# A decoder layer on eight cores: attention in pairs of heads, thirteen tile pairs beside the projection, new places in the feed-forward

## The chip, the cores and the metric

The kernel runs on the eight cores of one Trainium2 chip, 128 query rows on each, with no exchange between them. The metric is the device time of the slowest core in microseconds (us). Before the change the median of three runs was 434.22 us (433.8 to 446.55).

## What is computed

One post-norm decoder layer in float32, cut to what matters here:

```python
x = layernorm(x + attention(x))     # 16 heads of 64, rotary q and k, causal, scores / sqrt(64), then @ Wo
x = layernorm(x + q1 @ q2)          # both fake-quantized: clip(round(t / s + z), 0, 255); q2 is ctx (1024 x 1024)
x = layernorm(x + ffn(x))           # relu(x @ Wg) * (x @ Wu) @ Wd, plus rank-16 terms
# Wg, Wu, Wd (1024 x 2752) are stored as codes: W = NF4[code] * absmax, one absmax for 64 values
```

## The kernel before

**Tiles of codes.** The three feed-forward matrices come as 66 tiles of 128x1024 int32 codes, worked on in 33 pairs ("duos"). Nothing looks NF4 up; a sum of bent lines gives it. ScalarE first writes a bend of the codes into the tile's ring slot (`bend`), and then three terms, one for each step (`term`: PSUM buffer `terms`, one for each parity of the tile). VectorE adds each term, cut at a limit, to the ring slot (`step`). A stage is one step of both tiles of a duo: 3 stages a duo, 99 in all. A term waits for the step before it of the same parity, a step for its term. At last GpSimd multiplies the tile by its scales (`scale`), one duo behind. Code tiles land in 6 buffers, loaded two duos ahead, each as its last reader is done. The ring has 20 slots, and the first 16 tiles (of Wd) are stored to DRAM (`store`) and read back in the feed-forward (`late`).

**Phases.** Each is a block with a barrier behind it. The tables say how many duos run beside each: `A_DUOS` beside the projection, `B_DUOS` beside attention, one in the cross product, the rest in the feed-forward.

- Projection (`projection_phase`): 12 passes of TensorE for q, k and v. Two PSUM halves take turns; pass n waits for the rotation of pass n-2. VectorE rotates the eight q and k passes (`rotate`), and SyncE's queue moves each result into `qT` and `kT` by DMA (`gather`); rotation n waits for gather n-2. ScalarE copies the v passes out (`copy_values`). `RUNS` says after how many stages each pass is taken. SyncE issues everything in the order of due times worked out from `RUNS`: weights of q, k, v (7 slots), codes, scales, stores, gathers.
- Attention (`attention_phase`): 20 turns, a head a turn, heads and stages interleaved in the code of each engine. TensorE: scores, transposes two heads behind, values three behind. VectorE: `row_max`, its negative scale, `1/row_sum`, the normalisation of the 128x512 probabilities, the copy of a finished pair, a clamp of a ctx tile in the turns of `CLAMPS`, and the turn's stage. ScalarE: terms, exponent, copy of the turned probabilities. GpSimd: ctx tiles (scale, then after the clamp round to `ctx_q`), and a duo's scales between. ctx has 2 buffers; SyncE loads tile i when `ctx_done` says i-1, in order with the stores, and behind the last of them x and the output weights from the fourth on. Then TensorE projects with Wo, pair by pair, and after the fourth pair and the last sums the columns of all eight `ctx_q` tiles.
- Cross product, then feed-forward (`ffn_phase`): TensorE does gate and up of chunk c (512 columns, the sixth 256), turns h of chunk c-1 and multiplies chunk c-2 with Wd. `gate_ready`, `ready` and `turned` say behind which stage ScalarE does the relu, VectorE the product and ScalarE the copy of h for each chunk.

## Time and profile before

| | |
|---|---|
| median of 3 runs | 434.22 us |
| the profiled execution | 438.0 us, its slowest core's span 435.8 us |
| spans of the 8 cores | 425.2 to 435.8 us |
| granted TensorE clock, mean over the span | 0.931 to 0.940 |
| busy, slowest core | PE 347.2 us, VectorE (DVE) 323.5, ScalarE (ACT) 294.3, GpSimd (POOL) 184.0 |
| projection | 0 to 151.8 us, 11 duos |
| attention, to the first column sums | 151.8 to 232.4 us, 4 duos |
| rest of attention's block | 232.4 to 245.7 us |
| cross product | 245.7 to 265.1 us, 1 duo |
| feed-forward and last norm | 265.1 to 435.8 us, 17 duos |

Busy shares are means over phases with different limits, so each phase is read by itself. A line of the timeline gives the start, the duration of the merged run, engine, line, operation, and in brackets the idle time ahead of it with what ended it.

### The profile page before, as it was taken

To read this page: it belongs to the slowest core of one execution; us is meant where nothing else is said; L and a number is where in the kernel's file an instruction comes from. 1 tells how busy PE (TensorE), PEld (TensorE's weight loads), DVE (VectorE), ACT (ScalarE), POOL (GpSimd) and SP (SyncE) were. 2 spreads that over 40 slices of the span, in tenths; PEclk is the share of its full clock that TensorE was granted. 3 is DMA by queue.
4 is the path that set the end of the run, shared out by engine and by line. 5 is a ranking of instruction groups with operands and counts; after the bars stand their busy time and mean duration, and the time that the engine had idled before them with its cause. 6 is when DMAs were issued, how large, how long until landed. Compare 5 with 4: busy or idle time off the path is not lost. (4 is left out here: it accounts for less than half of the span.)

```text
span 435.8 us, 3739 instructions; the slowest of 8 cores (425.2 to 435.8 us)
## 1 busy us (share of the span) xinstructions
PE 347.2 (80%) x1088; PEld 174.0 (40%) x1094; DVE 323.5 (74%) x387; ACT 294.3 (68%) x348; POOL 184.0 (42%) x106
## 2 busy tenths in 40 slices
PE   1999499979999847878678355959999979779493
PEld 0345454664444314544443123424444434245161
DVE  0448758898666759799992479887888789788844
ACT  1556347765878738487891143999899999999910
POOL 1032216323444438556850044445654565456520
PEclk9999699989999997899989866988999999999798
DMA  8999995798665589347474335769647465352001
GB/s 240 307 338 290 293 303 194 208 265 289 226 193 185 180 211 341 125 145 234 145 244 168 116 153 136 282 253 362 233 146 298 144 208 185 105 195 96 0 2 48
DMA packets 26644, 88.07 MB, mean 202 GB/s; under 512 B 3712, under 2 KB 4864, under 8 KB 26560
## 3 DMA queue, kind: packets, MB, share of 16 engines
q1 hardware_dynamic: 25472, 83.64, 59.7%
q10 hardware_dynamic: 1152, 4.19, 2.8%
q8 instruction: 9, 0.15, 0.2%
q14 instruction: 11, 0.09, 0.1%
HBM read 76.29 MB, written 8.91 MB: 196 GB/s over the span
## 5 line engine op out<-in xcount | busy, mean ns | idle before, releaser
L225 POOL TENSOR_TENSOR ring<-ring,scale_rows 128x1024 f32<-128x1024 f32 x65 | 153.0, 2375 | 202.2 <-DVE ring L199 141.5
L199 DVE SCALAR_TENSOR_TENSOR ring<-terms,ring 128x1024 f32<-128x1024 f32 x132 | 158.2, 1221 | 44.8 <-ACT terms L183 44.3
L183 ACT ACTIVATE terms<-code 128x1024 f32<-128x1024 int32 x132 | 134.3, 1020 | 33.4 <-DVE ring L199 31.0
L199 DVE SCALAR_TENSOR_TENSOR ring<-terms,code 128x1024 f32<-128x1024 f32 x66 | 78.5, 1216 | 21.1 <-ACT terms L183 20.8
L1003 PE MATMUL gu<-ring,x2T 128*128 128x512 f32 (+1 forms) x192 | 82.1, 582 | 5.7 <-ACT h L1089 2.9
L167 ACT ACTIVATE ring<-code 128x1024 f32<-128x1024 int32 x66 | 68.9, 1043 | 16.9 <-DMA code<-in_codes 16.9
L183 ACT ACTIVATE terms<-ring 128x1024 f32<-128x1024 f32 x66 | 66.3, 1019 | 13.7 <-DVE ring L199 13.4
L393 PE MATMUL qkv_acc<-x_all,w_qkv_slots 128*128 128x512 f32 x128 | 58.5, 619 | 9.9 <-DMA w_qkv_slots<-in_w_qkv 9.9
L1003 PEld LDWEIGHTS gu<-ring,x2T 128*128 128x128 f32 x192 | 37.0, 198 | 49.1 <-issue 42.7
L395 PE MATMUL qkv_acc<-w_qkv_slots,x_all 128*128 128x512 f32 x96 | 41.9, 592 | 0.0
L393 PEld LDWEIGHTS qkv_acc<-x_all,w_qkv_slots 128*128 128x128 f32 x128 | 25.2, 199 | 41.7 <-issue 31.0
L1041 PE MATMUL y_acc<-late,hT 128*128 128x512 f32 x64 | 28.1, 592 | 0.0
L395 PEld LDWEIGHTS qkv_acc<-w_qkv_slots,x_all 128*128 128x128 f32 x96 | 18.2, 190 | 22.5 <-issue 22.5
L643 PE MATMUL out_ps<-col_term,v 128*64 128x128 f32 x128 | 19.3, 310 | 4.1 <-DVE oT L727 4.1
L643 PEld LDWEIGHTS out_ps<-col_term,v 128*64 128x64 f32 x128 | 15.3, 154 | 6.9 <-issue 6.9
L651 PE MATMUL o_acc<-wo_slots,oT 128*128 128x512 f32 x32 | 14.9, 607 | 3.9 <-DMA wo_slots<-in_w_o 3.9
L634 PE MATMUL turned<-ident,x 128*128 128x128 f32 x44 | 7.4, 295 | 13.0 <-ACT col_term L697 11.2
L1041 PEld LDWEIGHTS y_acc<-late,hT 128*128 128x128 f32 x64 | 11.9, 191 | 13.4 <-issue 13.4
L603 POOL TENSOR_SCALAR ctx_raw<-ctx_raw 128x1024 f32<-128x1024 f32 x8 | 8.8, 1101 | 17.5 <-DVE ctx_raw L711 17.5
L691 ACT ACTIVATE x<-o_acc,row_max 128x512 f32<-128x512 f32 x11 | 7.5, 685 | 12.6 <-DVE row_max L732 12.6
L597 POOL TENSOR_SCALAR ctx_raw<-ctx_raw,qc 128x1024 f32<-128x1024 f32 x8 | 9.8, 1236 | 12.5 <-DMA ctx_raw<-in_ctx 12.5
L730 DVE TENSOR_REDUCE row_max<-o_acc 128x1 f32<-128x512 f32 x16 | 10.9, 682 | 4.8 <-remote 3.5
(115 smaller groups left out, 309.9 us busy)
## 6 DMA issues: line engine op xcount, KB each, us to landing
code<-in_codes SPq DMA_DIRECT2D x58, 512.0 KB, 5.4
w_qkv_slots<-in_w_qkv SPq DMA_DIRECT2D x18, 512.0 KB, 8.8
spill<-ring SPq DMA_DIRECT2D x16, 512.0 KB, 7.1
late<-spill SPq DMA_DIRECT2D x16, 512.0 KB, 7.4
scale_rows<-in_scales SPq DMA_DIRECT2D x12, 512.0 KB, 6.4
ctx_raw<-in_ctx SPq DMA_DIRECT2D x8, 512.0 KB, 5.1
wo_slots<-in_w_o SPq DMA_DIRECT2D x8, 512.0 KB, 5.2
code<-in_codes ACTq DMA_DIRECT2D x8, 512.0 KB, 5.9
```

The source lines that it names most:

```text
L167: self.nc.scalar.activation(self.ring[:, p % RING], self.code[:, p % CODES], ACT.Prelu, scale=slope, bias=offset, alpha=below).then_inc(se ...
L183: self.nc.scalar.activation(self.terms[:, p % 2], source, ACT.Prelu, scale=slope, bias=offset, alpha=below).then_inc(self.term_ready, 1)
L199: self.nc.vector.scalar_tensor_tensor(out=acc, in0=self.terms[:, p % 2], scalar=limit, in1=summand, op0=cut, op1=ALU.add).then_inc(self.st ...
L225: self.nc.gpsimd.tensor_tensor(acc, acc, rows, ALU.mult).then_inc(self.weight_ready, 1)
L393: last = nc.tensor.matmul(bank, rows[:, cols], x_all[:, kt], **flags)
L395: last = nc.tensor.matmul(bank, x_all[:, kt, cols], rows, **flags)
L597: nc.gpsimd.tensor_scalar(t, t, qc[:, 5:6], qc[:, 3:4], ALU.mult, ALU.add).then_inc(ctx_scaled, 1)
L643: last = nc.tensor.matmul(out_ps[rows], v[:, j, h * HD:(h + 1) * HD], probT[:, h % 2, j], start=j == 0, stop=j == ST - 1)
L651: last = nc.tensor.matmul(o_acc[:, n], oT[:, p], wo[:, p % WO, n * BANK:(n + 1) * BANK], start=p == 0, stop=p == PAIRS - 1)
L730: nc.vector.tensor_reduce(row_max[:, i:i + 1], score[:, i % 2], AX_X, ALU.max).then_inc(max_done, 1)
L1003: last = nc.tensor.matmul(to, x2T[:, kt], tile[:, k * wide:(k + 1) * wide], start=kt == 0 and m == 0, stop=kt == KT - 1 and m == 1)
L1041: last = nc.tensor.matmul(y_acc[:, i], hT[:, f], tile[:, i * BANK:(i + 1) * BANK], start=f == 0, stop=False)
```

## The change

- **Attention**: 11 turns of a pair of heads. Both heads' scores are matmuls with 64 rows, so `qT` needs no split by a mask (it is gone from GpSimd's end of the projection). The scale moves into the q rotation table, and the maximum is negated as it is taken. Probabilities are not normalised; instead VectorE makes a 128x128 diagonal of `1/row_sum` for each head, and the transpose becomes an ordinary float32 matmul with it. `probT` has two homes. VectorE runs the stage of the turn before, its two steps apart, and clamps behind them. GpSimd scales ctx tiles, then a duo, then rounds.
- **Projection**: 13 duos, attention 3, so 16 are left for the feed-forward. `RUNS` is stretched to 39 stages. At each rotation's stage ScalarE bends up to two tiles ahead. A gather is 8 DMAs of 32 partitions, before 4 of 64.
- **Feed-forward**: new places for relu, product and copy. Before it, in the cross product, bends run as far as the ring allows.

```diff
-A_DUOS = 11
-B_DUOS = 4
+A_DUOS = 13
+B_DUOS = 3
...
+    def bends(self, act, end):
+        while self.next_bend < min(end, TILES):
+            self.bend(act, self.next_bend)
+            self.next_bend += 1
...
-            if (j, p % 2) in ((2, 1), (3, 0)) and duo + 1 < DUOS:
-                self.bend(act, 2 * duo + j)
+            if (j, p % 2) in ((2, 1), (3, 0)):
+                self.bends(act, 2 * duo + j + 1)
...
-RUNS = [3, 3, 1, 1, 4, 4, 1, 1, 3, 4, 4, 4]
+RUNS = [3, 4, 1, 1, 5, 4, 1, 1, 4, 5, 5, 5]
...
-                for e in range(2):
-                    for k in range(2):
-                        sp.dma_start(dst[e * HD:(e + 1) * HD, pair + k, 0:wide],
-                                      rotated[k * HD:(k + 1) * HD, n % 2, e, 0:wide]).then_inc(gathered[n % 2], 16)
+                for k in range(2):
+                    for m in range(2):
+                        for e in range(2):
+                            to, of = m * HD + e * HALF, k * HD + m * HALF
+                            sp.dma_start(dst[to:to + HALF, pair + k, 0:wide],
+                                         rotated[of:of + HALF, n % 2, e, 0:wide]).then_inc(gathered[n % 2], 16)
...
             for stage in range(end_stage):
                 deq.term(act, stage)
+                if stage in rotations:
+                    deq.bends(act, min(deq.next_bend + 2, 2 * (stage // STEPS) + CODES))
...
-        TRANSPOSE, VALUES, COPY_OUT = 2, 3, 4
-        TURNS = HEADS + COPY_OUT
-        CLAMPS = [1, 2, 8, 9, 13, 14, 18, 19]
+        TRANSPOSE, VALUES, COPY_OUT = 1, 2, 3
+        TURNS = PAIRS + COPY_OUT
+        CLAMPS = [1, 2, 4, 5, 6, 7, 9, 10]
...
-            for i in range(2):
-                scale_ctx(i)
-            for i in range(B_DUOS):
-                for tile in range(2 * i - 2, min(2 * i, KT)) if i else ():
-                    round_ctx(tile)
-                deq.on_gpsimd(pool, A_DUOS + i, A_DUOS + i + 1)
-                for tile in range(2 * i, min(2 * i + 2, KT)) if i else ():
-                    scale_ctx(tile)
-            for tile in range(2 * B_DUOS - 2, KT):
-                round_ctx(tile)
+            for k in range(KT // 2):
+                for i in (2 * k, 2 * k + 1):
+                    scale_ctx(i)
+                if k < B_DUOS:
+                    deq.on_gpsimd(pool, A_DUOS + k, A_DUOS + k + 1)
+                for i in (2 * k, 2 * k + 1):
+                    round_ctx(i)
...
+                for m in range(2):
+                    rows = slice(m * HD, (m + 1) * HD)
+                    nc.tensor.matmul(score[:, m], qT[rows, p], kT[rows, p], start=True, stop=False)
...
-                    last = nc.tensor.transpose(turned[:, j], prob(h)[:, j * P:(j + 1) * P], ident[:])
+                    last = nc.tensor.matmul(turned[:, j], prob(h)[:, j * P:(j + 1) * P], diag[:, h % 3],
+                                            start=True, stop=True)
...
+                work = [(stage, parity) for stage in stages_at(i - 1) for parity in range(2)] if i else []
+                for m, h in enumerate(range(2 * i, min(2 * i + 2, HEADS))):
                     dve.wait_ge(exp_done, h + 1)
                     nc.vector.reciprocal(row_sum[:, h:h + 1], row_sum[:, h:h + 1]).then_inc(inv_done, 1)
                     dve.wait_ge(inv_done, h + 1)
-                    nc.vector.tensor_scalar(prob(h), prob(h), row_sum[:, h:h + 1], None, ALU.mult
-                                            ).then_inc(norm_done, 1)
+                    wait(dve, turned_done, h - 2)
+                    nc.vector.tensor_scalar(diag[:, h % 3], ident[:], row_sum[:, h:h + 1], None, ALU.mult
+                                            ).then_inc(diag_done, 1)
+                    if m == 0 and work:
+                        deq.step(dve, work[0][0], (work.pop(0)[1],))
+                for stage, parity in work:
+                    deq.step(dve, stage, (parity,))
+                for tile in range(KT):
+                    if CLAMPS[tile] == i:
+                        clamp(tile)
...
+            deq.bends(act, min(2 * EARLY + 4, RING + SPILL))
             for stage in range(FIRST, EARLY * STEPS):
                 deq.term(act, stage)
...
-        gate_ready = [EARLY * STEPS + n for n in (4, 11, 20, 29, 38, 45)]
-        ready = [EARLY * STEPS + n for n in (7, 14, 22, 31, 40, 47)]
-        turned = [EARLY * STEPS + n for n in (8, 17, 25, 35, 42, 49)]
+        gate_ready = [EARLY * STEPS + n for n in (4, 10, 17, 25, 33, 39)]
+        ready = [EARLY * STEPS + n for n in (5, 12, 20, 27, 35, 40)]
+        turned = [EARLY * STEPS + n for n in (7, 15, 22, 30, 37, 42)]
```

GpSimd in attention, from its first instruction there: L597 scales two ctx tiles, L225 is a duo's scales, L603 with L605 rounds a tile. Before:

```order
L597 TENSOR_SCALAR ctx_raw<-ctx_raw,qc 128x1024 x2
L225 TENSOR_TENSOR ring<-ring,scale_rows 128x1024 x2
L603 TENSOR_SCALAR ctx_raw<-ctx_raw 128x1024
L605 TENSOR_SCALAR ctx_q<-ctx_raw 128x1024
L603 TENSOR_SCALAR ctx_raw<-ctx_raw 128x1024
L605 TENSOR_SCALAR ctx_q<-ctx_raw 128x1024
L225 TENSOR_TENSOR ring<-ring,scale_rows 128x1024 x2
L597 TENSOR_SCALAR ctx_raw<-ctx_raw,qc 128x1024 x2
```

And of the change (L593, L230, L599 and L601 are the same four):

```order
L593 TENSOR_SCALAR ctx_raw<-ctx_raw,qc 128x1024 x2
L230 TENSOR_TENSOR ring<-ring,scale_rows 128x1024 x2
L599 TENSOR_SCALAR ctx_raw<-ctx_raw 128x1024
L601 TENSOR_SCALAR ctx_q<-ctx_raw 128x1024
L599 TENSOR_SCALAR ctx_raw<-ctx_raw 128x1024
L601 TENSOR_SCALAR ctx_q<-ctx_raw 128x1024
L593 TENSOR_SCALAR ctx_raw<-ctx_raw,qc 128x1024 x2
L230 TENSOR_TENSOR ring<-ring,scale_rows 128x1024 x2
```

The second duo's scales stood ahead of the next two ctx tiles and now stand behind them: the rounding that frees their buffers is behind a duo.

VectorE in attention, one head before (L730 maximum, L732 its scale, L737 reciprocal, L739 normalisation, L711 clamp, L199 the stage's two steps):

```order
L730 TENSOR_REDUCE row_max<-o_acc 128x1
L732 TENSOR_SCALAR row_max<-row_max 128x1
L737 RECIPROCAL row_sum<-row_sum 128x1
L739 TENSOR_SCALAR mask<-mask,row_sum 128x512
L199 SCALAR_TENSOR_TENSOR ring<-terms,ring 128x1024 x2
```

And a turn of two heads now (turn 4):

```order
L742 COPY oT<-out_ps 128x128
L745 TENSOR_REDUCE row_max<-o_acc 128x1 x2
L751 RECIPROCAL row_sum<-row_sum 128x1
L754 TENSOR_SCALAR diag<-ident,row_sum 128x128
L204 SCALAR_TENSOR_TENSOR ring<-terms,ring 128x1024
L751 RECIPROCAL row_sum<-row_sum 128x1
L754 TENSOR_SCALAR diag<-ident,row_sum 128x128
L204 SCALAR_TENSOR_TENSOR ring<-terms,ring 128x1024
L726 TENSOR_SCALAR ctx_raw<-ctx_raw 128x1024
```

The steps stand between and behind the diagonals, and the clamp, which stood ahead of the steps, is last.

## Rows read from the trace of the kernel before

**Rows 1.** Windows: length, busy us (instructions) of PE, PEld, DVE, ACT, POOL; clock; DMA
```profile
0.00:151.80 151.80, 131.09 (x384) 66.97 (x384) 101.34 (x114) 93.70 (x99) 50.85 (x37) 0.97 0.82 252
151.80:232.40 80.60, 56.86 (x253) 33.06 (x259) 68.63 (x112) 55.77 (x86) 46.45 (x32) 0.92 0.66 209
232.40:245.70 13.30, 10.46 (x31) 4.29 (x30) 1.50 (x2) 0.00 (x0) 0.00 (x0) 1.00 0.24 80
270.80:417.00 146.20, 125.88 (x348) 58.76 (x348) 124.25 (x109) 134.28 (x145) 76.09 (x33) 0.95 0.55 190
```

**Rows 2.** Timeline of DVE in the projection: steps, and rotations 3 and 4
```profile
60.55 0.29 DVE L416 TENSOR_TENSOR v<-qkv_acc,cos_sin_q 128x128 f32<-128x128 f32 x1 [5.09 <-DMA kT<-v]
...
69.68 1.22 DVE L199 SCALAR_TENSOR_TENSOR ring<-terms,ring 128x1024 f32<-128x1024 f32 x1 [0.67 <-ACT terms L183]
...
72.71 0.68 DVE L416 TENSOR_TENSOR v<-qkv_acc,cos_sin_k 128x512 f32<-128x512 f32 x1
...
76.74 2.34 DVE L199 SCALAR_TENSOR_TENSOR ring<-terms,code 128x1024 f32<-128x1024 f32 x2
...
111.28 2.35 DVE L199 SCALAR_TENSOR_TENSOR ring<-terms,code 128x1024 f32<-128x1024 f32 x2 [2.23 <-ACT terms L183]
...
119.66 2.46 DVE L199 SCALAR_TENSOR_TENSOR ring<-terms,code 128x1024 f32<-128x1024 f32 x2
```

**Rows 3.** Timeline of SyncE's queue: the first gather's issue
```profile
35.05 2.53 SPq L306 DMA_DIRECT2D kT<-v  x4
```

**Rows 4.** Timeline of PE in the projection: q passes, first and last v pass
```profile
40.60 1.05 PE L391 MATMUL qkv_acc<-x_own,w_qkv_slots 128*128 128x128 f32 x8
...
49.74 3.38 PE L391 MATMUL qkv_acc<-x_own,w_qkv_slots 128*128 128x128 f32 x16 [6.30 <-DMA w_qkv_slots<-in_w_qkv]
...
95.31 10.46 PE L395 MATMUL qkv_acc<-w_qkv_slots,x_all 128*128 128x512 f32 x24
...
139.94 10.46 PE L395 MATMUL qkv_acc<-w_qkv_slots,x_all 128*128 128x512 f32 x24
```

**Rows 5.** Groups by line: count, busy us, mean ns, idle before them and releaser
```profile
L442 ACT ACTIVATE v<-qkv_acc 128x512 f32<-128x512 f32 x8 | 4.3, 594 | 6.3 <-PE qkv_acc L395 6.3
L739 DVE TENSOR_SCALAR x<-x,row_sum 128x512 f32<-128x512 f32 x11 | 9.8, 892 | 0.4
```

**Rows 6.** The same view, POOL's work on ctx tiles
```profile
L597 POOL TENSOR_SCALAR ctx_raw<-ctx_raw,qc 128x1024 f32<-128x1024 f32 x8 | 9.8, 1236 | 12.5 <-DMA ctx_raw<-in_ctx 12.5
L603 POOL TENSOR_SCALAR ctx_raw<-ctx_raw 128x1024 f32<-128x1024 f32 x8 | 8.8, 1101 | 17.5 <-DVE ctx_raw L711 17.5
```

**Rows 7.** Timeline in attention: two scale operations of POOL, VectorE's operations beside them
```profile
161.93 4.84 POOL L225 TENSOR_TENSOR ring<-ring,scale_rows 128x1024 f32<-128x1024 f32 x2
...
164.47 2.84 DVE L711 TENSOR_SCALAR ctx_raw<-ctx_raw 128x1024 f32<-128x1024 f32 x1
...
171.84 0.49 DVE L739 TENSOR_SCALAR x<-x,row_sum 128x512 f32<-128x512 f32 x1
```

**Rows 8.** DMA issues of ctx: count, KB each, median us from issue to landing
```profile
ctx_raw<-in_ctx SPq DMA_DIRECT2D x8, 512.0 KB, 5.1
```

**Rows 9.** Timeline of PE in attention: four transposes of one head
```profile
156.11 0.60 PE L634 MATMUL turned<-ident,x 128*128 128x128 f32 x4
```

**Rows 10.** Timeline late in the feed-forward: the sixth chunk, last step, last matmuls
```profile
384.63 1.97 PE L1003 MATMUL gu<-ring,x2T 128*128 128x256 f32 x8 [1.84 <-POOL ring L225]
...
392.80 1.03 ACT L183 ACTIVATE terms<-ring 128x1024 f32<-128x1024 f32 x1 [0.40 <-DVE ring L199]
...
395.29 2.36 DVE L199 SCALAR_TENSOR_TENSOR ring<-terms,ring 128x1024 f32<-128x1024 f32 x2 [0.21 <-ACT terms L183]
...
397.12 0.70 PE L1017 MATMUL gu<-gu_lora_b,gu_lora_t 32*128 32x256 f32 x4
...
417.01 2.35 DVE L218 TENSOR_TENSOR ring<-ring,scale_rows 128x1024 f32<-128x1024 f32 x1
...
427.85 1.12 PE L1078 MATMUL y_acc<-d_lora_b,d_lora_t 64*128 64x512 f32 x2
```

More of the change, by code:

```diff
@@ L174, in term @@
         slope, offset, below, _, _ = TERMS[j - 1]
-        if stage == 0:
-            self.bend(act, 0)
-            self.bend(act, 1)
-        for p in (2 * duo, 2 * duo + 1):
+        self.bends(act, 2 * duo + 2)
+        for p in (2 * duo + k for k in parity):
             if j == 1:
@@ L192, in step @@
         _, _, _, limit, cut = TERMS[j - 1]
-        for p in (2 * duo, 2 * duo + 1):
+        for p in (2 * duo + k for k in parity):
             acc = self.ring[:, p % RING]
@@ L635, in transpose, with values @@
                 last.then_inc(turned_done, 1)
-            def values(h):
-                pe.wait_ge(turned_copied, h + 1)
-                if h % 2 == 0:
-                    wait(pe, out_copied, h // 2)
-                rows = slice(h % 2 * HD, (h % 2 + 1) * HD)
+            def values(p):
+                pe.wait_ge(turned_copied, 2 * p + 2)
+                wait(pe, out_copied, p)
                 for j in range(ST):
-                    last = nc.tensor.matmul(out_ps[rows], v[:, j, h * HD:(h + 1) * HD], probT[:, h % 2, j],
-                                            start=j == 0, stop=j == ST - 1)
+                    for m in range(2):
+                        h = 2 * p + m
+                        last = nc.tensor.matmul(out_ps[m * HD:(m + 1) * HD], v[:, j, h * HD:(h + 1) * HD],
+                                                probT[p % 2][:, m, j], start=j == 0, stop=j == ST - 1)
@@ new lines, in copy_turned @@
+            def copy_turned(h):
+                act.wait_ge(turned_done, h + 1)
+                wait(act, pv_done, h // 2 - 1)
+                nc.scalar.activation(probT[h // 2 % 2][:, h % 2], turned[:], ACT.Copy).then_inc(turned_copied, 1)
+            for i in range(TURNS):
+                turned_pair = i - TRANSPOSE if 0 <= i - TRANSPOSE < PAIRS else None
+                if i < PAIRS:
+                    exponent(2 * i)
+                if turned_pair is not None:
+                    copy_turned(2 * turned_pair)
+                if i < PAIRS:
+                    exponent(2 * i + 1)
+                work = [(stage, parity) for stage in stages_at(i) for parity in range(2)]
+                for k, (stage, parity) in enumerate(work or [(None, 0)]):
+                    if stage is not None:
+                        deq.term(act, stage, (parity,))
+                        if stage % STEPS == 1 and parity == 1:
+                            deq.load_codes(act, stage // STEPS + 2)
+                    if k == 0 and turned_pair is not None:
+                        copy_turned(2 * turned_pair + 1)
```

128 lines of the change are left out of this document (50 added, 78 removed).

## The prediction

> **What bounds the kernel now.** I read the windows by phase first, then VectorE's and ScalarE's timelines, then SyncE's, GpSimd's and TensorE's where those two wait. No engine is the bound alone. In the feed-forward ScalarE is busy for 134.3 of 146.2 us [rows 1]: the pipeline of terms and steps sets the pace, 17 pairs of tiles. The last pair has no bends and takes about 7.1 us (six steps of 1.18, half of the 2.35), which leaves (146.2 - 7.1) / 16 = 8.7 us for each of the others. In the projection a stage without a bend is VectorE's 2.35 us for two steps; each bend that ScalarE puts between two terms leaves VectorE idle for 0.67, so a pair with its two bends takes 119.66 - 111.28 = 8.4 us [rows 2]. A k rotation stops the steps for 76.74 - 72.71 = 4.0 us, in which ScalarE has nothing to do. TensorE's v passes run unbroken from 95.3 to 150.4 us, and ScalarE's copies wait 6.3 us for them [rows 4, 5]: the end of the projection is TensorE's, with the pipeline 5 us of waits behind it. In attention VectorE is busy 68.6 of 80.6 us and GpSimd 46.5 [rows 1].
>
> The sum is made against the profiled execution, 438.0 us (span 435.8). The median of the runs shown is 434.2; I carry the difference over to it.
>
> **Projection: +5.4 us.** Six more stages at 2.35 are +14.1. Of some 24 bends behind the first pair, 13 (two at stages 3, 7, 9, 14, 18 and 19, one at 8) now lie under rotations; before, about 20 cost VectorE their 0.67, now 11: -5.9 [rows 2]. The code tiles they read must have landed; for those at stage 9 the load is issued only after stage 8, but rotation 3 waited 5.1 us for its gather anyway [rows 2], which covers it. With more to do, the pipeline no longer waits for v passes: of the 6.3 us [rows 5] in four copies the last one's, about 1.4, had no step behind it, so -4.9. A gather's issue took 2.5 us for four DMAs [rows 3]; eight take 5, and what stands behind them in the queue (weights, codes) comes 2.5 later. I take this as hidden but once: rotation 7 starts about 6 us after rotation 5 ends, its gather of k is issued over 5 and lands 3 later, +2.1. Bounds for the gathers: 0, if all are hidden, and 8 x 2.5 = 20, if none is. I stay near the low end, since only one of eight rotations waited for one before. 14.1 - 5.9 - 4.9 + 2.1 = +5.4. TensorE's v passes start 2 later and take the same 55.1, so it ends at 152.5, ahead of the steps at 155.7: VectorE and ScalarE become the bound here. GpSimd's split of q had ended before the phase did, and its loss gains nothing.
>
> **Attention to the first column sums: -9.5 us, now set by GpSimd and ctx.** VectorE's work falls: three stages fewer (7.1), normalisation (16 of 0.9 on the mean, 14 us [rows 5], a third of it blocked time) against a diagonal a quarter as wide, no scaling of the maximum. The turn with a stage is two maxima 1.3, two reciprocals and diagonals 0.9, two steps 2.35, copy and clamp 0.8, a wait for the exponent of about 0.5, blocked time about 0.5: 6.2 us, without a stage 4. Five and three of them: 43 us, and two short turns behind them: TensorE could project from about 50 us after the start. But the column sums need all ctx tiles. From the start of the phase:
>
> - tiles 0 and 1 are scaled by 10.1 us, where the duo's scales start [rows 7], which end at 15.0; rounding (1.1 for each half, 2.2 a tile [rows 6]) is done at 20, behind the clamp in turn 2;
> - the reload takes 5.1 [rows 8] and the scaling 1.2, to 26.4. The next duo's scales wait for its last step in turn 4 (its second at 30.2) and end at 32.6; tile 3 is clamped at the end of turn 5, 39.2, and rounded by 41.4;
> - reload and scaling to 47.7. The third duo's scales wait for turn 8 (51 to 52) and end at 55.8, two roundings at 60.2;
> - reload to 65.3, scaling 66.5, clamp and two roundings: 71.
>
> In the order before, a duo's scales hid the reload; now it stands bare three times. The clamps, last in their turns, also meet GpSimd's first scale operation: a VectorE operation of this kind that starts beside one is done only after it (the clamp at 164.47 took 2.84 us, to just behind the second scale operation's end at 166.77, where one with GpSimd idle takes 0.49) [rows 7]. Column sums at 71 instead of 232.4 - 151.8 = 80.6: -9.6, -9.5 with a little for the barrier. TensorE, whose first four output pairs would be through near 60 by 2 to 2.5 us each (held once more at 65, as the fourth output weight is loaded behind the last ctx tiles), waits 8 to 10 us. Bounds: 62, if turns cost nothing and only GpSimd's work and the loads count; 80, if every load and scaling takes the 10.1 us of the first two in place of 6.3. The stretch after stays at 13.3 [rows 1]: the waits for output weights go (-2), but after the idle time the clock falls; after 6.3 idle us sixteen records took 3.38 us, against 1.05 for eight before [rows 4]: +2.
>
> The transposes: four took 0.60 us, 0.15 each, in place of which stands a float32 matmul of 128x128, eight records in 1.05 for four: 0.26 at most [rows 4, 9]. Over 64 that is +7 us of TensorE, which has some 10 to wait anyway. The Trainium skill, TensorE: Matmul & The Clock Gate, section Terms, calls the transpose mode "4× faster for FP32". By that each would take 0.60 and the sum would be that of rival 4; the row of an ordinary float32 matmul of that size bears out 1.7 times.
>
> **Cross product: 0.** One bend moves ahead of two terms there, where ScalarE waits on both sides.
>
> **Feed-forward: -8.0 us.** One pair fewer: -8.7. The places of chunks 0 to 4 cost no wait by the same timeline. The sixth chunk's do: TensorE starts it when GpSimd hands over its pair (384.63), and is at its low-rank matmul, which the relu waits for, at 397.12, of which 0.7 was a wait that goes. The relu stood seven stages behind that pair's last stage and now stands four behind, at 392.80 + 1.03 = 393.8; ScalarE waits 3. VectorE's product, one stage on (395.29 + 2.36), waits for TensorE's up part, 3.7 us on at 400.8: 3.2 in all, +3.2. In exchange the tail shrinks: from the last step's end at 417.0 to the last matmul's at 429.0 took 12.0 us, since TensorE still had chunk 5 turned, its low-rank part and four tiles to do. Now only two tiles are left at that point: scale 2.35, then eight half-tile records and two low-rank products, some at the low clock since TensorE was idle before, 9.5 in all: -2.5 [rows 10]. -8.7 + 3.2 - 2.5 = -8.0. Bounds: -11 (no wait, warm clock) and -4 (both twice as bad).
>
> **Sum**: 5.4 - 9.5 - 8.0 = -12.1: 425.9 for such an execution, **422** for the median.
>
> **Rivals.**
>
> 1. The ctx chain does not bind: reloads land early and turns are short, TensorE reaches the column sums first, at 62 after the start. -9.5 becomes -18.5: 413. For it: GpSimd is busy only 46 of 80 us. Against: its waits are in series with VectorE's turns. Chance 0.22.
> 2. Bending ahead does nothing: ScalarE stands at a code tile not yet landed, or VectorE stands at gathers while it bends. The change then does not do there what it says. -5.9 goes: 428; with attention 4 worse, 432. For it: DMA is busy 0.82 of the projection. Chance 0.18.
> 3. Slower: SyncE's queue. Eight more DMAs for each pair of gathers, and steps that need the code or weight tile behind them. If each of eight gathers costs its extra 2.5 us, 20 less the 2.1 counted: +5.8 against before, 440. It decides from 14 us of waits for gathers, codes and weights beyond today's. For it: the 5.1 us wait of rotation 3. Against: the seven others did not wait for one. Chance 0.07.
> 4. The diagonal matmul takes four times the transpose, 0.60: +22 us of TensorE over eight turns, which then take 9 us, the column sums come at 86 and not 71: 437. Against: the row of that shape. Chance 0.03.
>
> The forecast has 0.50, from 417 to 429. The range, 8 in 10: 411 (rival 1 with the better half of the feed-forward's bounds) to 433 (rival 2's worse case). A measurement of this kernel can tell about 2% from no change: 425.5 and 442.9. Faster by more: 0.36 of the forecast's 0.50, and rival 1: 0.58. Within: 0.14, rivals 2 and 4 and most of 3: 0.37. Slower: 0.05.
>
> **What would show it.** Projection: last step at 153 to 159 us, stages under rotations followed by steps of 2.35 with no 0.67, copies of v without a wait. Attention: TensorE idle 6 to 12 us in all ahead of the column sums, released by GpSimd's ctx operation; VectorE idle at its last two clamps behind the scaling of ctx. Feed-forward: 16 pairs at 8.7, one wait of 3 us at the sixth chunk's relu or product, 9 to 10 us from last step to last matmul. Rotations waiting over 5 us each for gathers would make it rival 3; diagonal matmuls of 0.6 us, rival 4. If the pace of 8.7 itself moved, the whole sum would be wrong.

## The result: 447.4 us, slower by 2.9%

The changed kernel takes 447.37 us (median of four runs, 445.68 to 448.07) where the kernel before takes 434.85 on the same chip: a ratio of 1.029, 95% interval 1.025 to 1.034. (In some executions the cores of one die show a lower granted clock than the others and the time is some per cent longer; the ratios here and below leave those out.) The forecast was 422, with a range from 411 to 433. Its profiled execution took 445.68 us, with a span of 443.9 on core 3.

The table gives each phase as the mean over the eight cores of a profiled execution, with lowest and highest core in brackets. The marks are the end of VectorE's last step in the projection, the start of TensorE's first column sums, the end of its second column sums, the start of the first transpose of x in the feed-forward, the end of the last step, the end of the last matmul, and the end of the execution.

| us | before | after | forecast | measured |
|---|---|---|---|---|
| projection, to its last step | 149.4 (146.8-151.4) | 161.7 (158.8-164.1) | +5.4 | +12.3 |
| attention, to the first column sums | 77.0 (74.6-82.0) | 77.0 (74.5-80.1) | -9.5 | 0.0 |
| column sums to column sums | 11.2 | 11.6 | 0 | +0.4 |
| to the feed-forward | 20.3 | 20.5 | 0 | +0.2 |
| feed-forward steps | 151.8 | 152.1 | -5.5 | +0.3 |
| tail, last step to last matmul | 12.2 | 9.8 | -2.5 | -2.4 |
| span | 428.7 | 439.5 | | +10.8 |

The first thing to see is in the column of before: its slowest core, the one whose rows the forecast used, spent 82.0 us on attention; the other seven spent 74.6 to 77.4.

The phases of after on its slowest core, in the view of [rows 1] (length; busy us and instructions of PE, PEld, DVE, ACT and POOL; granted clock; DMA share; GB/s):

```profile
0.00:163.50 163.50, 132.94 (x384) 69.53 (x384) 113.25 (x126) 110.24 (x115) 57.26 (x31) 0.93 0.86 263
163.50:240.90 77.40, 51.94 (x321) 31.82 (x322) 55.38 (x87) 45.58 (x75) 40.75 (x30) 0.85 0.58 190
273.00:426.20 153.20, 137.46 (x386) 65.78 (x386) 122.21 (x110) 130.21 (x143) 76.09 (x33) 0.95 0.56 181
```

VectorE's work in attention did fall, to 55.4 us, and the phase is no shorter. In the feed-forward ScalarE is busy for 130.2 of 153.2 us with one pair fewer than before: it stands still for longer.

**Projection.** SyncE's queue, then ScalarE, then VectorE, around rotations 2 and 3, and rotation 7 (start, duration, instruction, count, and in brackets the idle time before it with its releaser):

```profile
48.65 5.00 SPq L311 DMA_DIRECT2D kT<-v  x8
56.37 0.91 SPq L134 DMA_DIRECT2D code<-in_codes  x2
```
```profile
54.00 1.06 ACT L174 ACTIVATE ring<-code 128x1024 f32<-128x1024 int32 x1 [5.99 <-DMA code<-in_codes]
65.87 2.24 ACT L174 ACTIVATE ring<-code 128x1024 f32<-128x1024 int32 x2 [6.11 <-DMA code<-in_codes]
```
```profile
56.01 2.36 DVE L204 SCALAR_TENSOR_TENSOR ring<-terms,ring 128x1024 f32<-128x1024 f32 x2 [2.08 <-ACT terms L188]
60.85 0.29 DVE L413 TENSOR_TENSOR v<-qkv_acc,cos_sin_q 128x128 f32<-128x128 f32 x1 [2.49 <-DMA kT<-v]
69.06 4.67 DVE L204 SCALAR_TENSOR_TENSOR ring<-terms,ring 128x1024 f32<-128x1024 f32 x4 [4.46 <-ACT terms L188]
108.34 0.29 DVE L413 TENSOR_TENSOR v<-qkv_acc,cos_sin_q 128x128 f32<-128x128 f32 x1 [6.54 <-DMA kT<-v]
```

ScalarE wants to bend two tiles ahead of their time and stands at codes that have not landed; those of its second wait SyncE issued at 56.37. VectorE, which should find its next terms ready behind the rotation, waits 2.1 and 4.5 us for them. In four steps without a bend between them (69.06) the 0.67 is gone, as forecast.

**Attention.** GpSimd from its reloads of ctx on (not every line), a diagonal and a clamp of VectorE, and TensorE's end:

```profile
193.36 1.20 POOL L593 TENSOR_SCALAR ctx_raw<-ctx_raw,qc 128x1024 f32<-128x1024 f32 x1 [5.99 <-DMA ctx_raw<-in_ctx]
198.17 2.73 POOL L230 TENSOR_TENSOR ring<-ring,scale_rows 128x1024 f32<-128x1024 f32 x1 [1.30 <-DVE ring L204]
211.71 1.19 POOL L593 TENSOR_SCALAR ctx_raw<-ctx_raw,qc 128x1024 f32<-128x1024 f32 x1 [3.42 <-DMA ctx_raw<-in_ctx]
217.64 4.67 POOL L230 TENSOR_TENSOR ring<-ring,scale_rows 128x1024 f32<-128x1024 f32 x2 [4.74 <-DVE ring L204]
231.72 1.19 POOL L593 TENSOR_SCALAR ctx_raw<-ctx_raw,qc 128x1024 f32<-128x1024 f32 x1 [5.12 <-DMA ctx_raw<-in_ctx]
234.73 1.20 POOL L593 TENSOR_SCALAR ctx_raw<-ctx_raw,qc 128x1024 f32<-128x1024 f32 x1 [1.81 <-DMA ctx_raw<-in_ctx]
239.47 1.04 POOL L601 TENSOR_SCALAR ctx_q<-ctx_raw 128x1024 bf16<-128x1024 f32 x1
```
```profile
194.47 2.49 DVE L754 TENSOR_SCALAR diag<-ident,row_sum 128x128 f32<-128x128 f32 x1
232.95 0.69 DVE L726 TENSOR_SCALAR ctx_raw<-ctx_raw 128x1024 f32<-128x1024 f32 x1 [8.56 <-POOL ctx_raw L593]
```
```profile
223.29 5.42 PE L649 MATMUL o_acc<-wo_slots,oT 128*128 128x512 f32 x12
237.35 3.75 PE L649 MATMUL o_acc<-wo_slots,oT 128*128 128x512 f32 x4 [8.64 <-DMA wo_slots<-in_w_o]
240.89 1.95 PE L658 MATMUL turned<-ctx_q,mask_b 128*128 128x512 bf16 x8
```

This is the chain of the forecast: bare reloads, then the clamp behind the scaling. Two chains end together, though. The ctx tiles are done at 240.5 (239.47 + 1.04), and TensorE comes from its fourth output pair at the same moment; its wait of 8.6 us was ended by that pair's weight, not by GpSimd as the forecast had it. The weight's load stands behind the last ctx tiles in SyncE's queue.

**Late feed-forward**, to be held against [rows 10]: ScalarE, TensorE, VectorE.

```profile
392.42 0.60 ACT L1118 ACTIVATE hT<-gu 128x512 f32<-128x512 f32 x1 [2.89 <-PE gu L1055]
399.91 0.47 ACT L1112 ACTIVATE h<-gu,gate_rate 128x256 f32<-128x256 f32 x1 [1.71 <-PE gu L1040]
411.87 0.39 ACT L1118 ACTIVATE hT<-gu 128x256 f32<-128x256 f32 x1 [3.47 <-PE gu L1055]
```
```profile
385.32 6.58 PE L1026 MATMUL gu<-ring,x2T 128*128 128x256 f32 x16 [4.41 <-POOL ring L230]
407.97 3.48 PE L1064 MATMUL y_acc<-ring,hT 128*128 128x512 f32 x4 [4.44 <-POOL ring L230]
411.24 0.59 PE L1055 MATMUL gu<-ident,h 128*128 128x128 f32 x2
```
```profile
401.33 2.35 DVE L204 SCALAR_TENSOR_TENSOR ring<-terms,ring 128x1024 f32<-128x1024 f32 x2 [1.88 <-ACT terms L188]
413.21 2.36 DVE L204 SCALAR_TENSOR_TENSOR ring<-terms,ring 128x1024 f32<-128x1024 f32 x2 [3.54 <-ACT terms L188]
```

Three waits of ScalarE, 8.1 us together, in place of the one of 3 that was forecast. The longest has a cause in TensorE's order: it turns the sixth chunk (411.24) behind a down tile that waits 4.44 us for GpSimd, and ScalarE's copy of it stands ahead of the terms.

### The profile page after: what moved, and what is told of

It is laid out like the page before. It is cut to its first block and busy times, and to the rows that moved or that the text cites. A ratio compares the mean times of both kernels' runs of the same rounds, so it can differ in the third digit from the quotient of the medians.

```text
span 443.9 us, 3889 instructions; the slowest of 8 cores (434.8 to 443.9 us)
## 1 busy us (share of the span) xinstructions
PE 348.6 (79%) x1158; PEld 176.7 (40%) x1158; DVE 318.2 (72%) x371; ACT 296.1 (67%) x348; POOL 180.0 (41%) x96
## 3 DMA queue, kind: packets, MB, share of 16 engines
q1 hardware_dynamic: 26272, 84.69, 60.2%
## 5 line engine op out<-in xcount | busy, mean ns | idle before, releaser
L230 POOL TENSOR_TENSOR ring<-ring,scale_rows 128x1024 f32<-128x1024 f32 x65 | 152.6, 2369 | 210.8 <-DVE ring L204 154.8
L204 DVE SCALAR_TENSOR_TENSOR ring<-terms,ring 128x1024 f32<-128x1024 f32 x132 | 157.8, 1220 | 54.9 <-ACT terms L188 54.5
L1026 PE MATMUL gu<-ring,x2T 128*128 128x512 f32 (+1 forms) x192 | 83.2, 590 | 6.1 <-POOL ring L230 5.4
L390 PE MATMUL qkv_acc<-x_all,w_qkv_slots 128*128 128x512 f32 x128 | 57.4, 609 | 11.0 <-DMA w_qkv_slots<-in_w_qkv 11.0
L1026 PEld LDWEIGHTS gu<-ring,x2T 128*128 128x128 f32 x192 | 38.0, 204 | 49.5 <-issue 40.9
L649 PE MATMUL o_acc<-wo_slots,oT 128*128 128x512 f32 x32 | 16.4, 660 | 9.5 <-DMA wo_slots<-in_w_o 9.5
L1064 PE MATMUL y_acc<-ring,hT 128*128 128x512 f32 x24 | 15.8, 787 | 9.4 <-POOL ring L230 9.4
L388 PE MATMUL qkv_acc<-x_own,w_qkv_slots 128*128 128x128 f32 x64 | 11.4, 345 | 13.5 <-DMA w_qkv_slots<-in_w_qkv 13.5
L593 POOL TENSOR_SCALAR ctx_raw<-ctx_raw,qc 128x1024 f32<-128x1024 f32 x8 | 9.6, 1195 | 29.1 <-DMA ctx_raw<-in_ctx 29.0
L620 PE MATMUL o_acc<-kT,qT 64*128 64x512 f32 x32 | 10.9, 764 | 8.6 <-PEq L256 6.7
L631 PE MATMUL turned<-diag,x 128*128 128x128 f32 x88 | 12.7, 289 | 6.0 <-ACT col_term L694 3.9
L1064 PEld LDWEIGHTS y_acc<-late,hT 128*128 128x128 f32 x64 | 11.9, 191 | 13.4 <-issue 13.4
L388 PEld LDWEIGHTS qkv_acc<-x_own,w_qkv_slots 128*128 128x128 f32 x64 | 10.7, 255 | 14.4 <-DMA w_qkv_slots<-in_w_qkv 13.9
```

What stands on the lines that cost most here:

```text
L204: self.nc.vector.scalar_tensor_tensor(out=acc, in0=self.terms[:, p % 2], scalar=limit, in1=summand, op0=cut, op1=ALU.add).then_inc(self.st ...
L230: self.nc.gpsimd.tensor_tensor(acc, acc, rows, ALU.mult).then_inc(self.weight_ready, 1)
L388: last = nc.tensor.matmul(bank[:, 0:T], rows[:, cols], x_own[:, kt], **flags)
L390: last = nc.tensor.matmul(bank, rows[:, cols], x_all[:, kt], **flags)
L620: nc.tensor.matmul(score[:, m], qT[rows, p], kT[rows, p], start=True, stop=False)
L631: last = nc.tensor.matmul(turned[:, j], prob(h)[:, j * P:(j + 1) * P], diag[:, h % 3], start=True, stop=True)
```

## The experiments

They ran on other chips than the first, and there TensorE was mostly granted a lower clock in the v passes, so each run is compared with the kernel before, or the changed one, beside it, and every edit is read in its own phase (means over eight cores of one profiled execution, as above). In the control run of the changed kernel core 1 still had the full clock in the v passes and core 2 had 0.81 (min, median, max ns of one; first and last start; the row of a core each):

```profile
L392 PE MATMUL qkv_acc<-w_qkv_slots,x_all x96: 592/592/595, 94.4 to 148.9; 128*128 128x512 f32 x96
```
```profile
L392 PE MATMUL qkv_acc<-w_qkv_slots,x_all x96: 698/698/702, 96.4 to 163.0; 128*128 128x512 f32 x96
```

The v passes take 67.4 us instead of 55.1, TensorE ends the projection, and what the steps lose ahead of it is hidden.

| run | median us | before beside it | ratio, 95% interval |
|---|---|---|---|
| e1_ffn_late | 450.6 | 455.1 | 0.988, 0.981-0.995 |
| e2_no_bends | 458.4 | 455.1 | 1.004, 1.000-1.008 |
| e4_limit4 | 459.2 | 455.1 | - |
| c_after | 459.1 | 452.2 | - |
| m1_limit_order_turn | 439.1 | 452.2 | 0.955, 0.943-0.966 |
| m2_nobends_wo_turn | 451.5 | 452.2 | 1.002, 0.995-1.008 |
| b_best | 441.6 | 455.1 | 0.970, 0.965-0.975 |
| b_split12_4 | 440.5 | 455.1 | - |
| b_split12_3 | 447.9 | 455.1 | 0.982, 0.978-0.987 |
| z_after | 459.9 | 454.8 | - |
| z_best | 441.0 | 454.8 | - |

A dash means that there is no ratio; phases are then read from cores, not from the median. e3_gather4, m3_gather4_noscale and the runs whose names begin with v leave work out or compute other numbers with the same work, so they are not in the table and only their phases are read.

### Feed-forward: the places

```diff
-gate_ready (.., 25, 33, 39)  ready (.., 27, 35, 40)  turned (.., 30, 37, 42)
+gate_ready (.., 26, 35, 42)  ready (.., 28, 37, 44)  turned (.., 32, 39, 46)
```

> The changed kernel, with the places of feed-forward chunks 3, 4 and 5 put back to those before the change, three stages earlier for the missing pair (relu 26, 35, 42; product 28, 37, 44; turned copy 32, 39, 46). Theory A (the late places cost waits): the last four pairs of the changed kernel took 7.8 us longer than before, with waits of ScalarE of 2.9 for the turned h of chunk 4, 1.7 for the relu's gate part and 3.5 for the turned h of chunk 5. These waits go, the tail from the last step to the last matmul grows from 10.9 back to 12: the feed-forward falls by 6 to 7 us, from 170.9 to about 164, the kernel from 447 to 441. Theory B (TensorE or GpSimd binds the late feed-forward whatever the places): the waits move to the tail and the gain is under 2 us.

On the two cores with a clock of 0.87, steps of 144.3 us instead of 152.1; the other six, at 0.82, were held by TensorE at 152 to 154 (on core 0 it was busy for 154.2 of the 160 us from 280 on, on core 4, at 144.3, for 141.5). The tail grew to 12.4. Theory A holds where TensorE has the clock for it: the places cost 7.8 us of steps. The tail has its row in core 5 of this run:

```profile
404.06 0.70 PE L1055 MATMUL gu<-ident,h 128*128 128x128 f32 x2 [6.20 <-DVE h L1147]
```

TensorE waits 6.2 us for the sixth chunk's product, which is now two stages later than it need be. One stage earlier for the sixth chunk (relu 41, product 43, copy 45; in m1_limit_order_turn, v_nobends, b_best) keeps the steps at 144.2 and gives a tail of 7.6 to 8.1 on all cores of z_best.

The turn of the sixth chunk ahead of the down tile, in m2_nobends_wo_turn at the changed kernel's places, gave 148.7 us of steps (148.3 to 149.9), 3.5 less than the control, the size of the 3.47 at 411.87. With later places it does nothing for the steps, and the tail is longer with it: 10.2 in m1_limit_order_turn, against 8.9 in v_nobends without.

### Projection: three edits under a TensorE at 0.81

```diff
-                if stage in rotations:
-                    deq.bends(act, min(deq.next_bend + 2, 2 * (stage // STEPS) + CODES))
```

> The changed kernel without the bends ahead of their time under the rotations of the projection; each bend stands between two terms again, as before the change. Theory A, the forecast's: the 13 bends moved saved 5.9 us, so the projection grows by about 6, from 164.1 to 170. Theory B, the forecast's second rival: ScalarE's waits for codes (32.0 us in the changed kernel, 16.9 before) eat what they save; the two waits of 6.0 for codes issued only after stage 8 go, VectorE's waits of 2.1 and 4.5 behind them too, and the projection stays within 2 us of 164.

> The changed kernel with the gathers of the rotated q and k as four DMAs of 64 partitions each in the pattern before the change, instead of eight of 32; this leaves rows of two heads mixed, so attention computes other numbers with the same work. Theory A (SyncE's queue is what the projection lost, the forecast's third rival): eight gathers issued in 5.0 to 6.5 us each fall to 2.5 to 3, the wait of 6.5 at rotation 7 falls to about 2, weights land earlier, TensorE's v passes start near 97 instead of 102, and the projection ends 5 to 8 us earlier, near 157. Theory B: the queue was hidden except at rotation 7; 2 us earlier (the forecast's term) or less.

```diff
-                    deq.bends(act, min(deq.next_bend + 2, 2 * (stage // STEPS) + CODES))
+                    deq.bends(act, min(deq.next_bend + 2, 2 * (stage // STEPS) + 4))
```

> The changed kernel with bends ahead only up to the pair after the current one (their codes landed long ago), not two pairs after. Theory A (bends two pairs ahead stand at codes that can only be issued after the last term of two pairs ago): ScalarE's waits of 6.0 at codes 10 and 11 go, VectorE's waits of 2.1 and 4.5 behind them too, and the projection ends 4 to 6 us earlier than 164.1. Theory B: ScalarE would wait at the same place for its next bend between terms, the gain is under 1 us.

The last steps came at 163.2, 164.0 and 162.9 us, against 163.6 in e1_ffn_late, whose projection is the changed kernel's. All of them ended 0.3 us ahead of TensorE's last v pass: undecided.

### Projection: TensorE taken out

```diff
-                                last = nc.tensor.matmul(bank, x_all[:, kt, cols], rows, **flags)
+                                last = nc.tensor.matmul(bank[:, 0:BANK // 2], x_all[:, kt, cols], rows[:, 0:BANK // 2], **flags)
```

> The kernel before with v passes of 256 instead of 512 columns (half of v is not computed), so that TensorE can't end the projection. If TensorE set its end (149 us over the cores, v passes 55), the last step comes 4 to 5 us earlier, near 145, and ScalarE's copies of v wait for nothing. If the pipeline of steps did, it stays at 149.

> The changed kernel with v passes of 256 columns. The last step stays at 161 to 162 us if the pipeline of steps sets it, as it ended 7 us behind TensorE. Against the kernel before with the same edit: by the forecast's terms (six stages 14.1, bends saved 5.9, rotation 7 2.1) 10.3 later; if the bends save nothing, 16.

> The changed kernel with v passes of 256 columns and no bends under rotations. Forecast's theory: 5.9 us later than with them. Rival (ScalarE's waits for codes eat them): within 2. Also, by phase: the fourth output weight is loaded ahead of x in SyncE's queue (column sums set by the ctx chain: no change; 77), and the feed-forward has the later places alone, without TensorE's turn of the sixth chunk ahead: steps 144.2, tail 12 instead of the 10.4 that the turn ahead gave.

> The changed kernel with v passes of 256 columns and bends ahead only to the next pair, whose codes have landed. If two-pair bends cost waits for codes (6.0 twice at codes 10 and 11, with 2.1 and 4.5 of VectorE's behind them): the last step 4 to 6 us earlier than with them; if not, within 1. Attention: the second duo's scales behind its ctx tiles' rounding, the third duo's behind the last rounding, clamps at turns 1, 2, 4, 4, 6, 6, 8, 9, and the fourth output weight loaded ahead of x. By the ctx chain its tiles are done near 61 us after the start instead of 67, and the output weight, issued when TensorE has projected once at 58, lands 5 later: first column sums at 66 to 67. If TensorE's own work or VectorE's turns were the bound: 70, as before this edit. Feed-forward: places of chunks 3 to 5 as before the change and the sixth chunk's turn ahead: steps 144.2, tail 11 to 12.5.

> The changed kernel with v passes of 256 columns, no bends ahead, and gathers as four DMAs of 64 partitions instead of eight of 32 (rows of two heads mixed). Against 157.5 us for the last step with eight: if SyncE's queue cost the projection (the forecast's third rival), 5 us or more earlier; by the forecast's term 2 earlier; if hidden, within 1.

| v passes halved, us | rotation 7 done | from there to the last step | last step |
|---|---|---|---|
| before, eleven pairs | 101.9 | 44.5 | 146.4 (144.5-147.7) |
| thirteen pairs, four DMAs a gather, no bends ahead (v_gather4) | 99.6 | 55.3 | 154.9 (152.6-157.9) |
| the same with eight DMAs (v_nobends) | 101.2 | 56.8 | 157.9 (155.5-159.9) |
| and bends ahead to the next pair (v_limit4) | 100.6 | 56.8 | 157.4 (154.3-160.9) |
| and bends ahead as in the change (v_after) | 103.7 | 54.5 | 158.3 (153.6-160.5) |

So of 11.9 us, the two pairs cost 8.5, the split gathers 3.0 (v_gather4 ran on another chip than the rest), and bending ahead, by two pairs or by one, is worth nothing that shows beside a spread of some 2 us between cores: as in the change, it gives 2.3 us behind rotation 7 and costs 2.5 ahead of it.

The middle column answers more, as it hardly varies between cores. With the v passes whole, the first result has 49.2 us there in the kernel before (48.7 to 49.6) and 53.9 in the changed one, on all eight cores. Halving them takes 4.7 from the kernel before (44.5 on all eight cores) and nothing from the changed one (53.9 to 56.3). So the v passes did cost the kernel before 4.7 us, and that wait is gone in the change, as the forecast said. Thirteen pairs have four more stages behind rotation 7, which cost 10.8 (55.3 against 44.5), and two more ahead of it, which cost nothing here: v_gather4 is through rotation 7 earlier than the kernel before.

The waits say why bending ahead gives nothing (engine, line, what it waited for; total us, times, longest). VectorE in v_after (core 3) and v_nobends (core 6), then ScalarE in both:

```profile
DVE ring L204 <- ACT terms L188: 36.0, 17, 15.6
```
```profile
DVE ring L204 <- ACT terms L188: 37.8, 23, 16.7
```
```profile
ACT ring L174 <- DMA code<-in_codes: 28.8, 8, 9.9
ACT terms L188 <- DVE ring L204: 17.0, 26, 4.3
```
```profile
ACT terms L188 <- DVE ring L204: 29.0, 25, 4.8
ACT ring L174 <- DMA code<-in_codes: 17.0, 3, 10.8
```

Six of VectorE's waits are gone, but behind the start-up wait (the longest) the total is 20.4 us with bends ahead and 21.1 without. ScalarE waits the same 46 us in both, only for codes instead of for VectorE.

### Attention

```diff
-                if k < B_DUOS:
-                    deq.on_gpsimd(pool, A_DUOS + k, A_DUOS + k + 1)
+                if k == 0:
+                    deq.on_gpsimd(pool, A_DUOS, A_DUOS + 1)
                 for i in (2 * k, 2 * k + 1):
                     round_ctx(i)
+                if 0 < k < B_DUOS:
+                    deq.on_gpsimd(pool, A_DUOS + k, A_DUOS + k + 1)
```

> The changed kernel itself, as the control for the three beside it. On this chip, as on the first: projection (last of its steps) 159 to 164 us over the cores, first column sums 74 to 80 behind it, steps of the feed-forward 152, tail from the last step to the last matmul 9 to 12. If the chip grants a lower TensorE clock, as in the last call (v passes in 67.4 us instead of 55.1 on every core), the projection is TensorE's and its variants can't differ by much.

> One edit in each of three phases, read by phase. Projection: bends ahead only to the next pair. Theory A (codes not yet landed): 4 to 6 us less than the control; theory B: under 1. Attention: GpSimd scales the second and third duo behind the rounding of its ctx tiles instead of ahead, with the clamps at turns 1, 2, 4, 4, 7, 7, 9, 9. Theory A (the ctx chain of GpSimd with its bare reloads of 7 to 8 us sets the first column sums): the reloads lie beside duo scales again, column sums 5 to 8 us earlier; theory B (TensorE and the output weights, or VectorE's turns, set them): under 1.5. Feed-forward: places of chunks 3 and 4 as before the change, those of chunk 5 one stage earlier than before, and TensorE turns the sixth chunk ahead of the down tile that waits for GpSimd: steps 144 to 145 instead of 152, and a tail of 10 to 11 instead of the 12.5 that the late places alone gave.

> One edit in each phase, read by phase. Projection: no bends under rotations. The forecast's theory: 6 us more than the control; the rival (they save nothing): within 2. Attention: output weights 3 to 7 are loaded by ScalarE's queue instead of SyncE's, where they stand behind the last ctx tiles. If the ctx chain alone sets the column sums: under 1 us; if the fourth output weight does (landed 3.6 us ahead of them in the changed kernel): they come no earlier than the ctx tiles either, under 1.5, but TensorE's wait of 8.6 us falls on the ctx tiles instead of the weight. Feed-forward: places as in the changed kernel, only the sixth chunk's turn ahead of the down tile. It takes away the wait of 3.5 us for the copy of the turned h of chunk 5: steps 148.5 instead of 152.

> Projection: gathers as four DMAs of 64 partitions (rows of two heads mixed). If SyncE's queue cost what the projection lost, 5 to 8 us less than the control; if it was hidden, under 2. Attention: GpSimd's scale operations of three duos touch 8 of 1,024 columns (those weights stay unscaled), 14 us of GpSimd's work less, everything else the same. If the ctx chain sets the column sums, they come earlier by 8 us or more, until TensorE and the fourth output weight hold them; if VectorE's turns or ScalarE do, under 2. If blocked time of VectorE beside GpSimd's scales matters, the turns get shorter too: eight turns end 2 to 4 us earlier. Feed-forward unchanged.

First column sums 76.6 us after the last step in the control, 70.3 with GpSimd's new order, 71.3 without its scale operations. Theory A: the chain over GpSimd was the bound, with the fourth output weight behind it in SyncE's queue. The weight alone was not: v_nobends loads it ahead of x and leaves GpSimd's order, and has its column sums at 75.9, v_after beside it at 76.5. On five of its cores the last ctx tile ended TensorE's wait (core 3):

```profile
234.38 1.90 PE L656 MATMUL turned<-ctx_q,mask_b 128*128 128x512 bf16 x8 [0.95 <-POOL ctx_q L599]
```

In m1_limit_order_turn the two scale operations cover the reload (GpSimd, then TensorE; core 3):

```profile
217.99 4.68 POOL L230 TENSOR_TENSOR ring<-ring,scale_rows 128x1024 f32<-128x1024 f32 x2
222.65 2.93 POOL L593 TENSOR_SCALAR ctx_raw<-ctx_raw,qc 128x1024 f32<-128x1024 f32 x2
229.12 1.04 POOL L601 TENSOR_SCALAR ctx_q<-ctx_raw 128x1024 bf16<-128x1024 f32 x1
```
```profile
231.15 3.75 PE L651 MATMUL o_acc<-wo_slots,oT 128*128 128x512 f32 x4 [5.31 <-DMA wo_slots<-in_w_o]
```

Now the tiles are done at 230.2 and TensorE is held by the fourth output weight. Taking the ctx tiles 4 us earlier still, in v_limit4 (done at 222.1 on core 2, 63.5 after its last step, against 67.6 here), left the column sums where they were (71.2). TensorE, on that core:

```profile
227.49 3.75 PE L653 MATMUL o_acc<-wo_slots,oT 128*128 128x512 f32 x4 [3.91 <-DMA wo_slots<-in_w_o]
```

The expected 66 to 67 missed twice. The load was issued at 220.2, 61.6 after the last step and not 58, and beside x and two codes it took 7.3 us and not 5.

The output weights on ScalarE's queue (m2_nobends_wo_turn) made the column sums 8 us later, 85.0, where I had put 1.5 at most: their issues stand behind terms that wait for VectorE, and VectorE waits for its last clamps.

```profile
236.83 1.30 ACTq L712 DMA_DIRECT2D wo_slots<-in_w_o  x3
```
```profile
240.72 3.75 PE L644 MATMUL o_acc<-wo_slots,oT 128*128 128x512 f32 x4 [14.22 <-DMA wo_slots<-in_w_o]
```

### The sum, and where the pairs belong

> The changed kernel with what the runs before bear out: no bends ahead under rotations, GpSimd's second duo scaled behind its ctx tiles and the third behind the last, clamps at turns 1, 2, 4, 4, 6, 6, 8, 9, output weights 3 and 4 loaded ahead of x, later places of feed-forward chunks 3 to 5 (26, 35, 41; 28, 37, 43; 32, 39, 45), TensorE's own order unchanged. Column sums: the ctx tiles are done near 61 us after the start; if the fourth output weight binds and x took its bandwidth, 66 to 68 instead of 70.2; if the two loads don't compete, 70. Feed-forward steps 144.2, tail 8 to 10. On this chip, where the kernel before took 452 to 456, 434 to 438; on one like the first, 420 to 424.

> As b_best, but twelve pairs in the projection and four in attention. On the pipeline's terms three stages fewer in the projection are 5 to 7 us less there where TensorE is not at its lower clock in the v passes, and nothing where it is (it ended at 162 to 165 whatever the steps did). In attention three stages more on VectorE (7 us): if the output weight and TensorE's chain bind the column sums, which VectorE's turns feed, they come 4 to 6 later; if VectorE has that time idle, no later.

> As b_best, but twelve pairs in the projection, three in attention, and so seventeen in the feed-forward, as before the change (its places of before, the last chunk's one stage earlier). Feed-forward 8.7 us longer by the pace of a pair. Projection 5 to 7 us less where TensorE is at full clock in the v passes, and nothing where it is at 0.81. Attention as b_best. So slower than b_best by 2 to 9 us.

> The changed kernel, on the chip of the run beside it. By its phases 2 to 3% slower than before where TensorE has its full clock in the v passes; where it is granted 0.81 there, TensorE ends the projection in both kernels and the changed one is within 1.5% of before.

> The best version by phases (no bends ahead, GpSimd's new order, later places). Against the changed kernel: projection 2 less at full clock and 0 at 0.81, column sums 6 to 7 less, feed-forward steps 7.8 less, tail 1 to 3 less: 15 to 19 us in all. Against the kernel before: 0.965 to 0.975.

b_best is 3.0% faster than before and missed its 434 to 438 by 4 us, since TensorE held the steps on six cores (153 to 154 us; 144.2 on the two at 0.87). The same kernel beside the changed one (z_best, z_after): 441.0 against 459.9 by the medians, 432.4 against 449.2 by the fastest executions, so 17 to 19 us less. The profiled execution of z_best has, as means, column sums at 70.8 instead of 78.6, steps of 144.2 on every core and a tail of 7.7. m1_limit_order_turn has 0.955 on its chip; it was not run beside b_best, so which is better is open. Both beat the kernel before and the changed one, by edits of order alone.

Twelve pairs in the projection and four in attention: column sums at 70.1 where b_best has 72.2, so three more stages there cost nothing, and the projection, held by TensorE, gained nothing: 440.5 us. Twelve and three, with seventeen in the feed-forward: 6.3 slower. No run has twelve and four where TensorE has its full clock in the v passes; by the 8.5 us for two pairs my estimate is about 4 less there.

## Why the prediction was wrong

**Projection, +5.4 forecast, +12.3.** One large term failed, one was too small, one held, and one was too large by two stages. Split at the end of rotation 7, the phase grew by 7.6 us ahead of it (100.2 to 107.8) and by 4.7 behind it (49.2 to 53.9).
- "-5.9, bends under rotations": 0 within a microsecond. This is the step that failed. The forecast took each 0.67 that vanished as gain and costed the codes at stage 9 as covered by rotation 3's gather. VectorE waited 2.49 us at that rotation and then 4.46 for ScalarE. This was its rival 2, given 0.18, for the reason it gave. And where the codes were there (v_limit4), the time that VectorE won between terms came back as waits elsewhere.
- "-4.9, v waits": held, 4.7. Four stages at 2.35 less this wait are the 4.7 measured behind rotation 7.
- "+2.1, gathers": 3.0, right in kind and a little short. Rotation 7 waited 6.54 us for its gather.
- "+14.1, six stages": with no bends ahead and four DMAs, 8.5. The four stages behind rotation 7 cost their full time, and the two ahead of it, 4.7 in the sum, did not show: 99.6 us against 101.9 at that mark, though on two chips.
- What stays open: the changed kernel was through rotation 7 at 107.8 us on the first chip, and at 103.7 to 105.8 in v_after, c_after, e1_ffn_late and z_after, which do the same work up to there. No run shows where those 2 to 4 us come from. They hide in part that the six stages were costed too high.

**Attention, -9.5 forecast, 0.0.** The main path was right: GpSimd's chain, clamps behind ctx, a wait of TensorE of 8.6 us. It was the fourth output weight that ended this wait, 73.2 us after the start of the phase (164.1 on core 3) where the forecast had it at 65. The base was off, and so were two sizes.
- The base. 80.6 was core 0. Its first output pair started at 222.75, that of core 3 at 217.58, though their projections ended within 0.1 us of each other; the mean to the same mark is 5 us less. A phase that one core has longer than seven others is no base for a difference.
- The reload. 5.1 us was the median of eight. In series, beside spills, codes and x, from the buffer's release to the start of scaling they took 7.2 (186.2 to 193.4), 4.6 (207.1 to 211.7) and 8.1 (226.6 to 234.7). Behind the first two GpSimd still waited for steps, 1.30 and 4.74 us, so only the last counts in full: 3.0 of the 5.4 by which 71 became 76.4.
- VectorE's turns. The other 2.3 were there before that reload: the third duo's two roundings ended 62.5 after the start and not 60.2, behind a duo that waited 4.74 us for VectorE's steps. A turn's blocked time was forecast as 0.5; single diagonals took 1.98 to 2.49 beside GpSimd (0.29 alone). (A clamp alone takes 0.68; the forecast's 0.49 is a row of half the width.) The one of 2.49 at 194.47 stands right ahead of the step that GpSimd awaits at 198.17. TensorE began its output pairs at 59 after the start, where the forecast had about 50, and then stood waiting.
- The diagonal matmul: eight records in 1.05, 0.26 each, as forecast; rival 4 is out.

**Feed-forward, -8.0 forecast, -2.1.** The pair fewer is worth 7.6 (151.8 to 144.2 with the later places; 8.7 forecast; what makes the difference was not looked into). The tail fell by 2.4, as forecast (2.5). What failed is "+3.2 for the sixth chunk": 7.8. I had followed the sixth chunk's relu and product and not its copy, nor the fifth's. "The places of chunks 0 to 4 cost no wait" missed 2.9 at 392.42, and the copy of chunk 5 another 3.5, through a tile in TensorE's order that the forecast had named as tail work only.

**Rivals.** The changed kernel landed on the side that had 0.05, by none of the four mechanisms alone: the missing 5.9 of rival 2, 0.9 more for the gathers than was counted (rival 3), an attention phase measured from one core's accident and two sizes in its chain, and 4.6 at the sixth chunk. The sum took each wait that would vanish as time gained; that held for the v passes and not for the bends.

## What to carry to other kernels

A wait that a row names is not a gain until what stands behind it in the next engine's queue is ready too: take the wait away in thought, walk to the next releaser, and count only what is left. Build a phase's base on all cores; the slowest core of one execution carries its own accident. When a work item moves from one place to another on an in-order engine, move its consumer's wait with it (relu, product, copy and TensorE's turn are four places, not one), and put long, slack work (GpSimd's scale operations) where a reload would otherwise be bare.

## What the runs showed of the hardware

- The same program was granted TensorE's upper level, 2.4 GHz, through the v passes on some cores and chips (clock 1.00, 592 ns a matmul record of 128x512) and a mean of 0.81 on others (698 ns), with TensorE busy for 52.0 of 52.0 us either way (c_after, cores 1 and 2, 97 to 149 us). The v passes took 12.3 us more at 0.81, as much as the change cost, and hid every edit of the projection. On the chips of the experiments, where this was the rule, the kernel before took 452 to 456 us, on the first 435.
- A gather in eight DMAs of 32 partitions keeps SyncE's queue for 5.0 to 6.5 us, against 2.5 for four of 64 [rows 3]; over eight gathers the kernel lost 3.0 us by it, not the 20 of their issue times.
- DMA issues by ScalarE stand in its program order: behind terms that waited, three issues of 0.4 us each made TensorE wait 14.2 us.
- Two float32 matmuls of 64 rows on different row halves overlap: their four records of 512 columns took 1.13 us together (the changed kernel, core 3), where four of 128 rows take 1.95 (z_best, core 3).

```profile
208.15 1.13 PE L620 MATMUL o_acc<-kT,qT 64*128 64x512 f32 x4
```
```profile
229.52 1.95 PE L651 MATMUL o_acc<-wo_slots,oT 128*128 128x512 f32 x4 [2.14 <-DMA wo_slots<-in_w_o]
```
